# Two weight-product loops reordered and made to wait by piece, a degree sum placed between products, a row spread split into two fp32r matmuls, and the last store split over two queues

## The edit

In the first layer, the four degree matmuls (two columns each) stand one by one between the first half of the low-times-high products, which go by chunks 0 and 1 for both row halves and then by chunks 2 and 3, each pair behind its own piece of `t_lo`. `z_low` goes through the chunks in order and waits for each piece of `w_lo` where it comes to it, not for both at the start. `spread_dinv` uses an fp32r all-ones tile and two fp32r diagonal tiles, high and low, so VectorE makes two more 128x128 tiles. The last store of 128 rows is halved: rows 0 to 63 by SyncE, rows 64 to 127 by ScalarE's queue.

```diff
-            for n, (h, span) in enumerate(OUT_PARTS):
+            for n, (h, span) in enumerate(OUT_PARTS[:-1]):
                 sp.wait_ge(res_made, n + 1)
                 sp.dma_start(out[h * P:(h + 1) * P, span], res[:, h, span]).then_inc(out_done, 16)
-            sp.wait_ge(out_done, 16 * len(OUT_PARTS))
+            sp.wait_ge(res_made, len(OUT_PARTS))
+            sp.dma_start(out[P:P + P // 2, LAST_SPANS[1]], res[0:P // 2, 1, LAST_SPANS[1]]).then_inc(out_done, 16)
+            sp.wait_ge(out_done, 16 * (len(OUT_PARTS) + 1))
...
+            act.wait_ge(res_made, len(OUT_PARTS))
+            act.dma_start(out[P + P // 2:2 * P, LAST_SPANS[1]], res[P // 2:P, 1, LAST_SPANS[1]]).then_inc(out_done, 16)
+            act.wait_ge(out_done, 16 * (len(OUT_PARTS) + 1))
...
             for h in range(NH):
-                nc.vector.tensor_scalar(diag[:, h], eye[:, P:2 * P], dinv[:, h:h + 1], None,
+                nc.vector.tensor_scalar(diag_hi[:, h], eye[:, P:2 * P], dinv[:, h:h + 1], None,
                                         ALU.mult).then_inc(diag_made, 1)
+            for h in range(NH):
+                dve.wait_ge(diag_made, h + 1)
+                nc.vector.scalar_tensor_tensor(out=diag_lo[:, h], in0=eye[:, P:2 * P], scalar=dinv[:, h:h + 1],
+                                               in1=diag_hi[:, h].bitcast(F32), op0=ALU.mult,
+                                               op1=ALU.subtract).then_inc(diag_made, 1)
...
-            for h in range(NH):
-                for q in range(NH):
-                    mm = nc.tensor.matmul(deg_ps[:, 2 * h:2 * h + 2], adj[:, q, h * P:(h + 1) * P], ones_r[:],
-                                          start=q == 0, stop=q == NH - 1)
-            mm.then_inc(deg_done, 1)
-            pe.wait_ge(tlo_made, 2)
-            for h in range(NH):
-                times_weight(sup_ps, 0, h, [(1, 0)], False, False)
+            for i in range(2):
+                for h in range(NH):
+                    for c in range(2 * i, 2 * i + 2):
+                        if i == 0:
+                            mm = nc.tensor.matmul(deg_ps[:, 2 * h:2 * h + 2], adj[:, c, h * P:(h + 1) * P], ones_r[:, 0:2],
+                                                  start=c == 0, stop=c == NH - 1)
+                            if h == NH - 1 and c == NH - 1:
+                                mm.then_inc(deg_done, 1)
+                        pe.wait_ge(tlo_made, i + 1)
+                        nc.tensor.matmul(sup_ps[h][:], t_lo[:, c, h * P:(h + 1) * P], w_hi[0][:, c],
+                                         start=False, stop=False)
...
-                low_wait(s)
+                slot = W_SLOT[s]
                 for h in range(NH):
-                    mm = times_weight(ps, s, h, [(0, 1)], False, done is not None)
+                    for c in range(DC):
+                        pe.wait_ge(wlo_made, PIECE * s + c // PC + 1)
+                        mm = nc.tensor.matmul(ps[h][:], t_hi[:, c, h * P:(h + 1) * P], w_lo[slot][:, c],
+                                              start=False, stop=done is not None and c == DC - 1)
...
-                pe.wait_ge(ones_made, 1)
-                pe.wait_ge(diag_made, NH)
+                pe.wait_ge(onesr_made, 1)
                 pe.wait_ge(b32_made, NH)
-                nc.tensor.matmul(bc_ps[:, 0:N], ones[:], diag[:].rearrange("p h n -> p (h n)"), start=True,
-                                 stop=True).then_inc(bc_done, 1)
+                for n, part in enumerate((diag_hi, diag_lo)):
+                    pe.wait_ge(diag_made, NH * (n + 1))
+                    mm = nc.tensor.matmul(bc_ps[:, 0:N], ones_r[:], part[:].rearrange("p h n -> p (h n)"),
+                                          start=n == 0, stop=n == 1)
+                mm.then_inc(bc_done, 1)
```

More of the change, by code:

```diff
@@ L88, in build @@
         eye = sb("eye", [P, P + N], F32)
-        ones = sb("ones", [P, P], F32)
-        ones_r = sb("ones_r", [P, 2], F32R)
+        ones_r = sb("ones_r", [P, P], F32R)
         half_neg = sb("half_neg", [P, NH], F32)
@@ L127, in build @@
         aw = sb("aw", [P, NH, N], F32)
-        diag = sb("diag", [P, NH, P], F32)
+        diag_hi = sb("diag_hi", [P, NH, P], F32R)
+        diag_lo = sb("diag_lo", [P, NH, P], F32R)
         p32 = sb("p32", [P, NH, N], F32)
@@ L161, in build @@
         out_done = sem("out_done")
-        iota_made, iota_cast, eye_clear, eye_made, ones_made, onesr_made, half_made = (sem(n) for n in (
-            "iota_made", "iota_cast", "eye_clear", "eye_made", "ones_made", "onesr_made", "half_made"))
+        iota_made, iota_cast, eye_clear, eye_made, onesr_made, half_made = (sem(n) for n in (
+            "iota_made", "iota_cast", "eye_clear", "eye_made", "onesr_made", "half_made"))
         edges_cast, ew_hi_made, ew_ready = sem("edges_cast"), sem("ew_hi_made"), sem("ew_ready")
@@ L231, in _ @@
                                     pattern=[[-1, P + N]], channel_multiplier=1).then_inc(eye_made, 1)
-            nc.gpsimd.memset(ones[:], 1.0).then_inc(ones_made, 1)
+            nc.gpsimd.memset(ones_r[:].bitcast(F32), 1.0).then_inc(onesr_made, 1)
             def src_group(g):
@@ L395, in _ @@
             nc.vector.memset(warm[:], 0.0).then_inc(warm_made, 1)
-            nc.vector.memset(ones_r[:].bitcast(F32), 1.0).then_inc(onesr_made, 1)
             dve.wait_ge(iota_made, 1)
```

## The program it belongs to

```
deg    = segment_sum(edge_weight, row)
dinv   = where(deg > 0, rsqrt(deg), 0)
norm_w = -dinv[row] * edge_weight * dinv[col]
out    = Tx0 @ W[0] + Tx1 @ W[1] + ...        # Tx1 = prop(Tx0), Tx2 = 2 prop(Tx1) - Tx0
x      = x + (xn @ lin_W.T + lin_b + leaky_relu(out + cheb_b))
```

## Where the time went without the edit

| what | us |
|---|---|
| time, median of three | 86.99 |
| the profiled execution's own time | 86.93 |
| its span | 85.1 |
| TensorE matmul busy in the span | 81.4 (96%) |
| VectorE busy | 65.3 (77%) |
| chain that ended last: TensorE's share of the span | 88% |
| one stretch of that chain: 16 products of a weight, from 48.92 | 3.64 |
| the chain's `spread_dinv` piece, from 52.56 | 0.43 |
| last piece of the chain: VectorE writes `res`, from 82.59 | 0.42 |
| a 128 KB store of the result, issue to landing, median | 1.7 |

### Its profile

The page is one execution under the profiler, slowest core; times in us unless marked ns, Lnnn a source line. Parts: engine busy times, 40 slices in busy tenths (PEclk is TensorE's granted clock), DMA queues, the critical chain, the costliest instruction groups (busy, mean ns, idle before and its releaser), DMA issues.

```text
span 85.1 us, 1181 instructions
## 1 busy us (share of the span) xinstructions
PE 81.4 (96%) x398; PEld 65.5 (77%) x398; DVE 65.3 (77%) x112; ACT 48.2 (57%) x92; POOL 9.7 (11%) x20
## 2 busy tenths in 40 slices
PE   5999999999999999999999999999999999999970
PEld 3779877874887776888888888888888888888960
DVE  3799998997995899999898053690487499796670
ACT  6097899678799799899900190650454220220400
POOL 6100613540026202000000030000000000000000
PEclk9999999999999999999999999999999999999999
DMA  0785379999999943799402750003920000000033
GB/s 15 257 269 221 81 185 389 400 402 384 375 404 413 402 154 108 233 398 322 178 0 23 264 206 0 0 0 43 368 82 8 0 0 0 0 0 0 0 123 123
DMA packets 6805, 14.54 MB, mean 171 GB/s; under 512 B 784, under 2 KB 1040, under 8 KB 6800
## 3 DMA queue, kind: packets, MB, share of 16 engines
q1 hardware_dynamic: 5152, 9.23, 34.2%
q0 software_dynamic: 1648, 5.24, 18.0%
HBM read 9.75 MB, written 0.52 MB: 121 GB/s over the span
## 4 chain that ended last, share of the span: by engine, by line
PE 88%; DVE 7%; issue 1%; DVEq 0%
PE bank L702 36%; PE bank L743 15%; PE bank L818 13%; PE bank L654 10%; PE bank L806 3%; PE bank L666 3%; PE bank L757 3%; DVE w_lo L439 3%; PE bank L727 2%; PE bank L672 2%; DVE t_hi L523 1%; DVE t L523 1%; DVE t_lo L533 1%; DVE wdst_r L426 1%; PE bank L718 1%
## 5 line engine op out<-in xcount | busy, mean ns | idle before, releaser
L439 DVE TENSOR_TENSOR w_lo<-raw,w_hi 128x1024 fp32r<-128x1024 f32 x14 | 16.4, 1219 | 0.0
L743 PE MATMUL bank<-wdst_r,src_r 128*128 128x512 f32 x64 | 15.3, 392 | 0.0
L301 ACT ACTIVATE wdst_r<-onehot,ew_hi 128x256 fp32r<-128x256 bf16 x32 | 13.9, 500 | 0.0
L743 PEld LDWEIGHTS bank<-wdst_r,src_r 128*128 128x128 f32 x64 | 11.9, 188 | 2.5
L702 PE MATMUL bank<-w_hi,t_hi 128*128 128x512 f32 x52 | 13.5, 397 | 0.0
L702 PE MATMUL bank<-w_hi,t_lo 128*128 128x512 f32 x52 | 13.1, 393 | 0.0
L702 PE MATMUL bank<-w_lo,t_hi 128*128 128x512 f32 x44 | 11.4, 398 | 0.1
L702 PEld LDWEIGHTS bank<-w_hi,t_lo 128*128 128x128 f32 x52 | 9.7, 188 | 2.1
L702 PEld LDWEIGHTS bank<-w_hi,t_hi 128*128 128x128 f32 x52 | 9.5, 188 | 2.2 <-issue 0.3
L293 ACT ACTIVATE w_hi<-raw 128x1024 fp32r<-128x1024 f32 x10 | 10.0, 1054 | 0.9 <-DMA raw<-wt 0.9
L702 PEld LDWEIGHTS bank<-w_lo,t_hi 128*128 128x128 f32 x44 | 8.2, 188 | 2.2 <-DVE w_lo L439 0.5
(11 more groups left out here) (110 smaller groups left out, 107.8 us busy)
## 6 DMA issues: line engine op xcount, KB each, us to landing
raw<-wt SPq DMA_DIRECT2D x6, 1024.0 KB, 5.7
src_r<-onehot POOLq DMA_DIRECT2D x2, 1024.0 KB, 10.5
src_r<-onehot POOLq DMA_DIRECT2D x4, 512.0 KB, 4.4
raw<-w SPq DMA_DIRECT2D x2, 512.0 KB, 5.3
w_hi<-wt POOLq DMA_DIRECT2D x1, 1024.0 KB, 8.8
x_sb<-x SPq DMA_DIRECT2D x2, 256.0 KB, 3.1
row_bias<-rows SPq DMA_DIRECT2D x1, 512.0 KB, 10.0
row_bias<-rows SPq DMA_DIRECT2D x1, 256.0 KB, 2.6
```

What stands on the lines that cost most here:

```text
L301: nc.scalar.activation(wdst_r[:, c, part], onehot[:, c // QUAD, 1, c % QUAD], ACT.Copy, scale=scale[:, c:c + 1]).then_inc(made, 1)
L439: nc.vector.tensor_tensor(w_lo[slot][:, part], raw[:, s % RAW, part], w_hi[slot][:, part].bitcast(F32), ALU.subtract).then_inc(wlo_made, 1)
L743: mm = nc.tensor.matmul(aw_ps[m][:], src_r[:, c % SRC_RING, m * P:(m + 1) * P], wdst_r[:, c].rearrange("p t n -> p (t n)"), start=c == 0, ...
```

## Expected

From about 34 us on, TensorE was taken to set the end, so savings there come out whole. Terms -0.46 (waits), +0.05 (degrees), -0.1 (spread), -0.05 (store) sum to -0.56, so 86.45 us; range 86.1 to 86.95 us.

## Measured

Change in run time: +0.62%.

| | before | after |
|---|---|---|
| time, median us | 86.97 | 87.57 (87.34 to 87.66) |
| ratio, 95% interval | 1 | 1.0062 (1.0041 to 1.0084) |
| the profiled execution's own time, us | 86.93 | 87.34 |
| its span, us | 85.1 | 85.6 |
| TensorE matmul busy, us | 81.4 | 81.0 |

A forecast was written before the change was run, and what follows sets the result against it.

The forecast's parts named there:

- the term of the last store: Last store, 64 KB on each of two queues instead of 128 KB on one: 0.05 us gained, most of 1.7 us fixed.
- the strongest way to a slower kernel: ScalarE's store lands its first transfer 1 us later than SyncE's: end about 87.5 us; slower by over 0.2% had chance 0.08.
- The degrees: First layer: degrees end about 0.7 us later, `sup_hi` perhaps 0.15 us late, mostly taken up again; 0.05 us lost.
- The waits by piece: `z_low` of weight 1: two products of chunks 0 and 1 fill TensorE's 0.51 us idle gap, saving 0.46 us.
- The spread of `dinv`: `spread_dinv`, 0.43 us of the chain: two fp32r matmuls, the second waiting until about 52.4 us; 0.1 us gained.

## Looking back

### Why the prediction was wrong

**The main cause: the halved store.** The forecast was 86.45 us (its own sum, 86.99 - 0.56, gives 86.43); 87.57 us was measured. The step that failed is the term of the last store. It was taken for a gain of 0.05 us, on the ground that most of a store's 1.7 us looked fixed; it was a loss of 0.55 us. With the halved store alone in the kernel before, the time was 87.56 us against 87.01, ratio 1.0061 (1.0039 to 1.0083), which is nearly all of the measured loss. With the store whole again and the rest of the change kept, it was 86.97 us. A store of 64 rows is dearer than one of 128 rows here: it takes 0.53 to 0.59 us to issue instead of 0.33 to 0.37, and 2.0 to 2.3 us to land instead of 1.7. The other queue is not the reason: the whole store by ScalarE cost nothing (87.01 us). Nor is running both at once needed: of two halves issued one after the other on SyncE, each took 2.0 us to land, and the kernel 87.87 us against 87.19. Side by side, ScalarE's half took 2.2 to 2.3 us, so the overlap may add the rest. Of the loss, about 0.34 us lie ahead of the first packet, which starts 1.13 us after the issue instead of 0.79 us, and about 0.24 us in the packets of the two halves, which start over 0.76 us instead of 0.52 us. Why the issue takes longer is not shown.

The Trainium skill, page "SBUF — State Buffer", section "Can I just issue two DMAs to hit both halves?", answers no: a single transfer has to span all 128 partitions to reach all the ports, and two that run at once, at partitions 0 and 64, reached only 6% more than a single one. By that rule, the trace agrees for the packets: those of one 64-row half start over 0.50 us, as long as those of the whole store with twice the bytes (0.52 us). The 6% are not seen at this size, since the two halves side by side took 0.76 us and not twice 0.50. The rule does not cover the 0.34 us ahead of the first packet.

The forecast did name ScalarE's store as the strongest way to a slower kernel, but for a first transfer that lands 1 us later than SyncE's on that queue. The whole store by ScalarE landed in 1.7 us, and in the changed kernel its half landed 0.2 us after SyncE's. That the 87.5 us named for this case is close to the measured 87.57 us is luck: what was slow is a store of half the rows, on either queue.

**The degrees: mechanism half right, size wrong.** The forecast had the degrees end about 0.7 us later and counted 0.05 us, since ScalarE had idle time before the high part of the support. With the store whole, the kernel took 86.97 us with the degrees between the products and 86.63 without: 0.34 us. In the trace, from the first degree matmul's weights to the first weighted product it was 21.93 - 15.03 = 6.90 us and became 22.13 - 14.93 = 7.20 us. The degrees did end 0.69 us later, counted from the first degree matmul (by the clock of the trace 0.59 us, at 16.22 instead of 15.63). ScalarE was not what mattered: counted from the first degree matmul, its high part starts 0.10 us later, where 0.15 us was forecast. The step that failed was to follow the delay through ScalarE alone. GpSimd takes the power -1/2 of the degrees (tile `dn`); it started 0.59 us later, at 16.51 instead of 15.92 us, and also took 1.78 us instead of 1.33, so VectorE, which now waited 0.66 us for it, wrote the scale `sup_scale` at 18.39 us instead of 17.76. VectorE's next tile moved along, and the low part of the support `sup_lo` behind it started 0.29 us later, counted from the first degree matmul; TensorE waited 0.65 us for it, where it had waited 0.43.

The same power takes 0.72 us for the layer norm. Here it ends about 0.55 us after an end of one of VectorE's two `w_lo` pieces: after the first (15.49 + 1.22 = 16.71) at 17.25 before, after the second (15.39 + 2.35 = 17.74) at 18.29 now. This fits a power that missed one opening between the pieces and waited for the next, so that degrees that ended 0.59 us later gave a power that ended 1.04 us later; no run moved the two apart, so the reason of the wait is argued, not shown.

The Trainium skill, "SBUF — State Buffer", section "Who interferes with whom", states that a VectorE instruction with two SBUF inputs and a GpSimd instruction that reads SBUF contend for one shared port, which is an exclusive lock. By that rule, the trace agrees on GpSimd's side, in 0.72, 1.33 and 1.78 us. On VectorE's side it shows no wait: the two pieces took 2.35 us together both times, also where the power ended in the middle of the second.

**The waits by piece: right, a little small.** 0.46 us was forecast, for two products in a gap of 0.51 us; 4.03 us became 3.67 us, so 0.36. The 0.51 us was read as idle time of TensorE's products, but the row is one of weight loads, which run ahead of them: loading stood idle from 33.56 us (34.07 - 0.51), while the products before the gap ran to 33.99 us (32.00 + 1.99, an end that the profile models).

**The spread of `dinv`: right.** 0.1 us was forecast, with the second matmul waiting for the low diagonal tiles; 0.43 us became 0.30 from its start to that of the next products (52.38 to 52.68).

**Not forecast: products of weights 4 and 5.** From the end of the spread to the last write, 82.59 - 52.99 = 29.60 us became 82.44 - 52.68 = 29.76 us: 16 products of these weights take 3.73 us instead of 3.67, at an unchanged granted clock of 1.0. The tiles had moved by 8 bytes; with 8 bytes put back, two of the three stretches took 3.66 to 3.68 us again, and half of the 0.15 us came back. That is part of the cause, and the rest is open.

**The sum.** Up to the last write, counted from the first degree matmul: +0.30 - 0.36 - 0.13 + 0.16 = -0.03 us where -0.51 was forecast (this matmul started 0.10 us earlier in the profiled run, which makes up most of the 0.15 us by which the last write is earlier); behind it, a loss of 0.55 us by the run with the halved store alone, where -0.05 was forecast. Waits by piece and the two-matmul spread without the other two parts took 86.63 us, ratio 0.997 (0.994 to 1.0); with 8 unused bytes that put the later tiles back, 86.54 us, ratio 0.9922 (0.9898 to 0.9946) against 87.19 us beside it, the best form measured.

### What to carry to other kernels

Don't count on a store halved by partitions to be quicker: here it cost 0.55 us. Try the smaller form alone on one queue before crediting a second queue. When a producer ends later, follow everything that it feeds up to the engine that sets the end, and look for an instruction on that way that already takes longer than its twin elsewhere: it may be waiting for something, and a small shift can grow there, as 0.59 us became 1.04 us here. Idle time of weight loads is not yet time to be gained: of 0.51 us, a finer wait gave back 0.36.

### What the runs showed of the hardware that was not expected

A store of 64 rows of 1 KB took longer to issue (0.53 to 0.59 us against 0.33 to 0.37) and to land (2.0 to 2.3 us against 1.7) than one of 128 such rows, on either hardware queue (ScalarE's half only beside SyncE's). A power of 128x2 values on GpSimd took 0.72, 1.33 or 1.78 us, by where it fell among VectorE's instructions, and VectorE's own pieces took 2.35 us in both cases. Moving tiles by 8 bytes went with 3.73 instead of 3.67 us per 16 products in two stretches that read them.
